# Decoder layer in float32 on one core: the drain and tail of the last group written out on their own

**Profile.** The page is one execution under the profiler, slowest core; times in us unless marked ns, Lnnn a source line. Parts: engine busy times, 40 slices in busy tenths (PEclk is TensorE's granted clock), DMA queues, the critical chain, the costliest instruction groups (busy, mean ns, idle before and its releaser), DMA issues.

```text
span 573.8 us, 9786 instructions
## 1 busy us (share of the span) xinstructions
PE 546.9 (95%) x3284; PEld 483.1 (84%) x3284; DVE 392.4 (68%) x727; ACT 326.2 (57%) x955; POOL 135.9 (24%) x201
## 2 busy tenths in 40 slices
PE   8999999999999999979999999999999999998565
PEld 6888888889888888968888888898888888897464
DVE  5588676744868997543667887655467888635783
ACT  3767767566566656445666656556557666554200
POOL 4543393530100035220000005323000004423111
PEclk9999999999999999988999999999999999999785
DMA  8897552221222322133122322132122222200001
GB/s 254 279 356 287 188 190 91 74 86 65 72 75 74 111 74 74 38 113 106 43 74 74 111 74 74 38 96 92 70 75 75 74 73 74 94 19 2 0 1 37
DMA packets 42836, 55.63 MB, mean 97 GB/s; under 512 B 3329, under 2 KB 26273, under 8 KB 42657
## 3 DMA queue, kind: packets, MB, share of 16 engines
q1 hardware_dynamic: 42784, 54.97, 29.4%
HBM read 44.45 MB, written 12.61 MB: 99 GB/s over the span
## 4 chain that ended last, share of the span: by engine, by line
PE 90%; issue 4%; DVE 4%; ACT 1%; DMA 0%; POOL 0%; DVEq 0%; ACTq 0%; POOLq 0%
PE bank_s L906 10%; PE bank_q L856 5%; PE bank_q L858 5%; PE bank_o L856 5%; PE bank_q L857 5%; PE bank_o L858 5%; PE bank_v L858 5%; PE bank_o L857 5%; PE bank_v L856 5%; PE bank_v L857 5%; PE bank_k L856 5%; PE bank_k L858 5%; PE bank_k L857 5%; PE bank_x L974 3%; PE bank_c L915 3%
## 5 line engine op out<-in xcount | busy, mean ns | idle before, releaser
L391 POOL TENSOR_TENSOR shared<-ctx_T 128x256 f32<-128x256 f32 (+7 forms) x128 | 67.3, 560 | 234.0 <-DVE ln L664 161.3
L476 ACT ACTIVATE probs<-bank_s,neg_max 128x128 f32<-128x128 f32 x256 | 90.5, 368 | 55.7 <-DVE neg_max L607 55.7
L631 DVE TENSOR_TENSOR v_sb<-bank_c,v_sb 128x512 f32<-128x512 f32 x64 | 44.2, 691 | 63.7 <-PE bank_c L917 63.6
L623 DVE TENSOR_TENSOR probs_lo<-probs,probs_hi 128x512 fp32r<-128x512 f32 x64 | 51.1, 799 | 37.1 <-ACT probs_hi L484 36.9
L856 PE MATMUL bank_o<-wo_hi,vals_hi 128*128 128x256 f32 x256 | 72.2, 282 | 0.9 <-DVE vals_lo L635 0.9
L858 PE MATMUL bank_o<-wo_hi,vals_lo 128*128 128x256 f32 x256 | 71.7, 280 | 0.0
L857 PE MATMUL bank_o<-wo_lo,vals_hi 128*128 128x256 f32 x256 | 71.7, 280 | 0.0
L906 PEld LDWEIGHTS bank_s<-arena 128*128 128x128 f32 x512 | 65.4, 191 | 3.2
L494 ACT ACTIVATE vals_hi<-v_sb 128x512 fp32r<-128x512 f32 x64 | 40.3, 629 | 48.8 <-DVE v_sb L631 46.2
L906 PE MATMUL bank_s<-arena 128*128 128x128 f32 x512 | 67.4, 274 | 0.0
L607 DVE TENSOR_REDUCE neg_max<-bank_s 128x4 f32<-128x512 f32 x64 | 44.1, 689 | 33.9 <-PE bank_s L906 33.4
(11 more groups left out here) (115 smaller groups left out, 1288.9 us busy)
## 6 DMA issues: line engine op xcount, KB each, us to landing
w_hi<-split_weights SPq DMA_DIRECT2D x48, 256.0 KB, 2.6
w_lo<-split_weights SPq DMA_DIRECT2D x48, 256.0 KB, 2.9
w_raw<-in_L_attn_w_qkv SPq DMA_DIRECT2D x32, 128.0 KB, 3.2
split_weights<-w_hi SPq DMA_DIRECT2D x16, 256.0 KB, 3.0
split_weights<-w_lo SPq DMA_DIRECT2D x16, 256.0 KB, 3.3
arena<-in_x SPq DMA_DIRECT2D x8, 256.0 KB, 4.2
shared<-in_L_attn_w_qkv SPq DMA_DIRECT2D x8, 256.0 KB, 4.1
shared<-in_L_attn_w_o SPq DMA_DIRECT2D x8, 256.0 KB, 4.7
```

The lines of the kernel that those rows point to most:

```text
L391: last = nc.gpsimd.tensor_tensor(o, k_i, k_j, ALU.mult)
L476: last = nc.scalar.activation(probs[:, b], bank_s[:, b * SEQ:(b + 1) * SEQ], ACT.Exp, bias=neg_max[:, h % 2, b:b + 1], accum_out=row_sum[: ...
L623: nc.vector.tensor_tensor(probs_lo[:, h % 2], probs[:, :, :], probs_hi[:, h % 2].bitcast(F32), ALU.subtract).then_inc(probs_lo_ready, 1)
L631: nc.vector.tensor_tensor(v, bank_c[:, :], v, ALU.mult).then_inc(vals_ready, 1)
```

**Starting point.**

| what | us |
|---|---|
| time, median of 3 runs | 573.87 (573.75 to 574.62) |
| the profiled execution's own time | 575.63 |
| its span in the trace | 573.8 |
| TensorE busy in 510 to 520 us | 10.00 of 10.00 |
| TensorE's first ones matmul on the probabilities of head 13 in the chain of waits | 517.37 |
| one convolution of one head at the full clock (six matmuls of 144 columns) | 0.74 |
| end of the last output product of attention | 532.56 |
| last addition to y ends, then the last store begins | 571.3 |

**Task.**

```python
x = x + attention(layernorm(x), w_qkv, w_o)              # 16 sequences, 128 tokens, 256 channels; 16 heads of 128
x = x + gated_conv(ctx, ctx, layernorm(x), ssm_kernel, D)
x = x + layernorm(x) @ binarize(weight).T + bias

# attention: values[k] = (sum over q of probs[q, k]) * v[k]
scores = einsum('bhqd,bhkd->bhqk', q, k) / sqrt(128)
probs = softmax(scores)
values = einsum('bhqk,bhkd->bhkd', probs, v)
# gated_conv: channels seen as 16 heads x 8; the convolution runs along the sequence
kv = einsum('bhil,bhjl->bijhl', k_, v_)
y = causal_convolution(kv, ssm_kernel) + kv * D
out = einsum('bijhl,bhil->bjhl', y, q_)
```

**Modification.** The last group gets convolutions 8 and 9 at slots of its own, and the scores of head 15. The call `group("after", ...)` is replaced by a `tail` on each engine, with several banks in place of `bank_x`, other orders on ScalarE, VectorE and GpSimd, semaphores by halves, and `warm` (matmuls of ones, 512 columns each, whose results nobody reads) between the steps on TensorE. In the group loops the tests on `kind == "after"` go away, and the branch of the last step is new.

```diff
-    SPILL = {(h // 2, 1 + h % 2 * 2): ("conv", CH // 2 + h) for h in range(CH // 2)}
+    SPILL = {(h // 2, 1 + h % 2 * 2): ("late", CH // 2 + h) for h in range(CH // 2)}
-            "after": {**SPILL, (5, 0): ("ln2", 0), (5, 1): ("ln2", 1), (10, 0): ("back", 0), (10, 1): ("back", 1),
-                      (11, 0): ("ln3", 0), (11, 1): ("lin", 0), (12, 0): ("ln3", 1), (12, 1): ("lin", 1)}}
+    LATE = 10
+    OWN_LAST = {(7, 0): ("ctx", 0), (8, 0): ("ctx", 1)}
+    for h, at in enumerate([(12, 2), (12, 3), (13, 1), (14, 0), (14, 2), (14, 3), (15, 0), (15, 1), (15, 2), (15, 3)]):
+        OWN_LAST[at] = ("conv", h)
+    USES = {"first": {**OWN, (6, 2): ("lin_w", 0)}, "middle": {**OWN, **FORMER}, "last": {**OWN_LAST, **FORMER}}
...
+        def tail_bank(n):
+            return [bank_qk[0], bank_qk[1], bank_v, bank_x, bank_qk[0], bank_qk[1]][n - LATE]
...
 @block.gpsimd
+            def tail(g):
+                products("tail", g, 3)
+                for k in (1, 2):
+                    for s in range(2):
+                        power(k, g - 1, s)
+                pool.wait_ge(ln_ready[2], 2 * g)
+                for s in range(2):
+                    add_bias("tail", g, s)
...
 @block.scalar
+                    if t == HEADS - 1 and last:
+                        probs_high(g + 1, -2)
                     read_bank(kind, g, (t, 3))
...
+            def tail(g):
+                vals_high(g, -3)
+                read_conv(10)
+                exps(g, -1)
+                vals_high(g, -2)
+                probs_high(g, -1)
+                read_conv(11)
+                read_conv(12)
+                read_conv(13)
+                vals_high(g, -1)
+                read_conv(14)
+                read_conv(15)
+                read_ln2(0, bank_s)
+                read_ln2(1, bank_c)
+                ln3_high(0, bank_s)
+                ln3_high(1, bank_c)
...
 @block.vector
-            def finish(g):
-
-                weigh(g, -3)
+            def tail(g):
+
                 row_inverse(g, -2)
                 divide(g, -2)
-                vals_low(g, -3)
+                weigh(g, -3)
                 probs_low(g, -2)
                 row_max(g, -1)
+                vals_low(g, -3)
                 weigh(g, -2)
                 row_inverse(g, -1)
                 divide(g, -1)
                 probs_low(g, -1)
                 weigh(g, -1)
                 vals_low(g, -1)
-                for s in range(2):
-                    sum_x2(g - 1, s)
-                    x2_moments(g - 1, s)
+
+                sum_x2(g - 1, 0, True)
+                x2_moments(g - 1, 0)
+                sum_x2(g - 1, 1, True)
                 ln_normalise(1, g - 1, x2, 0)
+                x2_moments(g - 1, 1)
+                mixing_piece("tail", g, ("mul", 0, 0))
                 ln_normalise(1, g - 1, x2, 1)
-                for piece in [("mul", 0, 0), ("mul", 0, 1), ("mul", 0, 2), ("mul", 1, 0), ("mul", 1, 1), ("mul", 1, 2),
+                for piece in [("mul", 0, 1), ("mul", 0, 2), ("mul", 1, 0), ("mul", 1, 1), ("mul", 1, 2),
                               ("add", 1, 0), ("add", 1, 1), ("add", 1, 2)]:
...
+                sum_x3(0, bank_v)
+                moments(0)
+                sum_x3(1, bank_qk[0])
                 ln_normalise(2, g - 1, x2, 0)
...
+                moments(1)
+                ln3_low(0, bank_s)
                 ln_normalise(2, g - 1, x2, 1)
...
+                ln3_low(1, bank_c)
+                sum_y(0, bank_qk[1])
+                sum_y(1, bank_x)
...
 @block.tensor
+                    if t == HEADS - 1 and last:
+                        scores(g, t)
                     write_bank(kind, g, (t, 3))
+
+            def tail(g):
...
+                late_conv(10)
+                late_conv(11)
+                column_sums(g, -2)
+                output_product("tail", g, -3)
+                late_conv(12)
+                late_conv(13)
+                column_sums(g, -1)
+                output_product("tail", g, -2)
+                late_conv(14)
+                output_product("tail", g, -1, True)
+                late_conv(15)
+                pe.wait_ge(probs_ready, END)
+                warm(6)
+                turn_ln2(0, bank_s)
+                pe.wait_ge(vals_ready, END)
+                warm(10, bank_c)
+                turn_ln2(1, bank_c)
+                pe.wait_ge(tail_conv_read, CH - LATE)
+                warm(4, bank_v)
+                sum_up(g, 0, bank_v).then_inc(tail_sum, 1)
+                pe.wait_ge(mix_ready, 2 * (g - 1) + 1)
+                back_to_tokens(range(2, NB), bank_qk[0]).then_inc(tail_sum, 1)
+                warm(10)
+                turn_ln3(0, bank_s)
+                warm(4, bank_c)
+                last_linear(0, bank_qk[1])
+                turn_ln3(1, bank_c)
+                warm(4, bank_x)
+                last_linear(1, bank_x)
```

More of the change, by code:

```diff
@@ L76, in bank_turn @@
         return before + order.index(use) + 1
+    END, SEEN = GROUPS * HEADS, bank_turn("last", LAST, ("conv", LATE - 1))
     def runs(kind, h):
-        return {"first": h >= 0, "middle": True, "last": True, "after": h < 0}[kind]
+        return kind != "first" or h >= 0
     ctx = ExitStack()
@@ L137, in decoder_layer @@
         gated = as_gated(shared[:, 0:PRODUCTS])
-        GATED = {"middle": [gated, gated], "last": [gated, gated], "after": [gated, as_gated(arena[:, :])]}
+        GATED = {"middle": [gated, gated], "last": [gated, gated], "tail": [gated, as_gated(arena[:, :])]}
         x2 = sb("x2", [NB, DM])
@@ L206, in decoder_layer @@
         y_biased = sem("y_biased")
+        tail_conv, tail_conv_read, tail_att = sem("tail_conv"), sem("tail_conv_read"), sem("tail_att")
+        tail_ln2, tail_ln2_read, tail_sum = sem("tail_ln2"), sem("tail_ln2_read"), sem("tail_sum")
+        tail_x3, tail_ln3, tail_hi, tail_lo = sem("tail_x3"), sem("tail_ln3"), sem("tail_hi"), sem("tail_lo")
+        tail_lin, tail_y = sem("tail_lin"), sem("tail_y")
         consts_ready, pad_zeroed, pad_ready = sem("consts_ready"), sem("pad_zeroed"), sem("pad_ready")
@@ L285, in store_y @@
                 for s in range(2):
-                    sp.wait_ge(x_read, bank_turn(kind, g, ("lin", s)))
+                    if kind == "tail":
+                        sp.wait_ge(tail_y, s + 1)
+                    else:
+                        sp.wait_ge(x_read, bank_turn(kind, g, ("lin", s)))
                     sp.dma_start(out_dram[p, :, 2 * s:2 * s + 2], y[:, 2 * s:2 * s + 2]).then_inc(y_free, 16)
@@ L350, in _ @@
             group("last", LAST, True)
-            store_y("after", GROUPS)
+            store_y("tail", GROUPS)
             sp.wait_ge(y_free, 32 * GROUPS + 16)
@@ L384, in products @@
                     pool.wait_ge(x_written, bank_turn(kind, g, ("conv", QH - 1)))
+                elif kind == "tail":
+                    pool.wait_ge(x_written, bank_turn("last", LAST, ("conv", 2 * QH - 1)))
                 else:
-                    pool.wait_ge(x_written, bank_turn(kind, g, ("conv", CH // 2)) - 1)
+                    pool.wait_ge(x_written, bank_turn(kind, g, ("late", CH // 2)) - 1)
                 for d in range(CI):
@@ L397, in add_bias @@
                     pool.wait_ge(y_free, 32 * (g - 1) + 16)
-                pool.wait_ge(x_read, bank_turn(kind, g, ("back", s)))
+                if kind != "tail":
+                    pool.wait_ge(x_read, bank_turn(kind, g, ("back", s)))
                 nc.gpsimd.tensor_tensor(y[:, 2 * s:2 * s + 2], x2[:, 2 * s:2 * s + 2],
@@ L427, in group @@
                         power(1, g - 1, 1)
-                    if t == 11 and kind != "after":
+                    if t == 11:
                         products(kind, g, 0)
-                    if t == 12 and kind != "first":
-                        for s in range(2):
[L432 to L435, removed]
+                    if t == 12:
+                        if kind != "first":
+                            power(2, g - 1, 0)
+                            power(2, g - 1, 1)
                         products(kind, g, 1)
-                    if t == 13 and kind in ("middle", "last"):
+                    if t == 13 and kind != "first":
                         add_bias(kind, g, 0)
                         add_bias(kind, g, 1)
-                    if t == 14 and kind != "after":
+                    if t == 14:
                         products(kind, g, 2)
+            def tail(g):
[6 more added lines that the diff above has]
+                    add_bias("tail", g, s)
             power(0, 0, 0)
@@ L450, in _ @@
             group("last", LAST, True)
-            group("after", GROUPS, True)
+            tail(GROUPS)
         @block.scalar
@@ L509, in read_bank @@
                     o, i = ctx_T[:, n].rearrange("p h b i -> p b h i"), b_h_i
-                elif what == "conv":
+                elif what in ("conv", "late"):
                     if n == 0 and kind != "first":
@@ L537, in group @@
```

(154 more changed lines are left out.)

2 lines of the change are left out of this document (removed).

**Outcome.** The edit saved 1.2% of the run time.

The changed kernel took 567.97 us in the median of five runs (564.64 to 568.79), the kernel before 573.87 (571.83 to 574.62): a ratio of 0.9877, with a 95% interval of 0.9843 to 0.9912. The time is 1.4 us above the range that was forecast, and 4.7 us above the forecast itself. Yet the profiled execution of the changed kernel has a span of 563.1 us, and its own time is 564.9. The five times stand in two bunches: 564.64 and 564.90 at a mean granted clock of 0.999, and 567.97, 568.57 and 568.79 at 0.994.

The account below looks back on a forecast made before the run. TensorE was taken as full up to 520 us, then a chain through all engines sets the end. Gains of 3.7 + 0.8 + 6.4 = 10.9 us gave 563.0, plus 0.3 for stores: 563.3 us, range 561.3 to 566.5.

Parts of the forecast that it names:

- the drain: Last heads up to the first addition to x2: new order adds x2's first half at about 529.0, not 532.65; 3.7 us.
- to the first gating multiplication: After x2: first half normalised before the second half's moments, so gating multiplications start at about 534.2, not 538.95.
- to the first addition to x3: Gating to layer norm 3: one normalisation now stands between the multiplications; VectorE's sums end near 549.0, not 553.1.
- to the last addition to y: From layer norm 3: full clock, separate banks and quicker normalisation shrink 17.0 to about 10.6 us; 6.4 us gained.
- The 0.3 us set aside for stores closer together: At the kernel's end: 0.3 us added to 563.0 because two stores come closer together.
- The strongest way to slower: Tail: clock falls anyway, 38 ones matmuls take 16 us in TensorE's order, time near 575 us; slower had chance 0.02.

**Why the prediction missed, and what it had right.**

The forecast was 563.3 us, 561.3 to 566.5; 567.97 was measured. The change was forecast to bring 10.9 us; it brings 8.5, and in the kernels as they stand that gain lies in a scatter of 4 to 6 us which the forecast did not see: 5.9 us between the medians of the first five executions of each, 8.9 between those of 6 later ones of the changed kernel and 17 of the kernel before. The missing microseconds of the drain alone, 2.3, would have left the forecast at 565.6, inside its range; what put the median outside is that three of the five executions of the changed kernel had TensorE's clock fall at a loop's edge ahead of the change. Those three took 567.97 to 568.79 us at a mean clock of 0.994, the two without it 564.64 and 564.90 at 0.999; the fall is read from a later trace of an execution at 0.994.

**The main cause of the measured gain** is the tail of the last group. There TensorE was nearly idle for long stretches and ran at half clock (0.50 in 540 to 545 us and again in 560 to 570 in the trace of the kernel before), and its steps, through one PSUM bank, alternated with those of the other engines. With the loop over the middle groups written out in both kernels, so that this edge stands ahead of the change in neither, the kernel before takes 570.26 us and the changed one 561.70, 8.56 us less. Ones matmuls alone, put into the old tail, give 566.17, so 4.1 us of it is TensorE's clock, whose mean rose from 0.978 to 0.996; the other 4.5 us are banks and orders. Taken out of the new tail they cost 3.45 us (565.15 at a mean of 0.982, against 1.0), which agrees in kind and nearly in size.

**Where those microseconds lie.** The traces of the two kernels with the loop written out, set against the row maximum that both have near 457 us (457.01 before, 457.45 after), give the time of each stage, and the trace of the old tail with ones matmuls (its own maximum at 457.43) splits them. All columns are us:

| stage | before | before, with ones matmuls | after | forecast gain | measured gain |
|---|---|---|---|---|---|
| drain: row maximum to first addition to x2 | 69.79 | 69.83 | 68.47 | 3.65 | 1.32 |
| to the first gating multiplication | 6.31 | 6.32 | 5.22 | 1.1 | 1.09 |
| to the first addition to x3 | 14.65 | 14.15 | 14.69 | -0.3 | -0.04 |
| to the last addition to y | 17.01 | 13.60 | 11.01 | 6.4 | 6.00 |

**The step that failed: the drain.** The forecast said that, step by step, the new order adds the first half of x2 3.65 us earlier, because VectorE is slowed less by GpSimd, divides head 14 sooner, and the last high part of the values no longer waits for a convolution's read. It is 1.3 us earlier; the mechanism was right in kind and the size was wrong. VectorE was indeed quicker. The traces of the two kernels as they stand share a reduction of row maxima ahead of the change, at 462.80 us before and 460.55 after. Counted from it, the row maximum of the last head came 0.95 us earlier (57.86 in place of 58.81 us). Yet the ones matmuls on that head's probabilities came 0.3 us later (63.71 in place of 63.41): what was gained had been lost between the two. The rows put the loss on ScalarE (kernel after, in order of time, the row maximum on VectorE and then ScalarE):

```profile
518.41 0.68 DVE L671 TENSOR_REDUCE neg_max<-bank_s 128x4 f32<-128x512 f32 x1
519.07 0.62 ACT L522 ACTIVATE vals_hi<-v_sb 128x512 fp32r<-128x512 f32 x1
519.59 0.40 ACT L591 ACTIVATE conv<-bank_q 128x288 f32<-128x288 f32 x1
519.88 0.37 ACT L504 ACTIVATE probs<-bank_s,neg_max 128x128 f32<-128x128 f32 x1
...
522.25 0.63 ACT L522 ACTIVATE vals_hi<-v_sb 128x512 fp32r<-128x512 f32 x1 [0.86 <-PE bank_o L954]
522.79 0.61 ACT L512 ACTIVATE probs_hi<-probs 128x512 fp32r<-128x512 f32 x1
```

The maximum was ready at 519.1, but the exponentials began at 519.88, behind the high part of head 13's values and a convolution's read: 0.8 us. The high part of head 14's values, next in ScalarE's order, had its input at 521.46 and began at 522.25; the high part of the last probabilities, whose input was ready at 522.32, stood behind it and began at 522.79: 0.5 us. And the last high part of the values, with its input, a multiplication of VectorE begun at 525.10, ready at about 525.8, began at 526.52: 0.7 us. Both late high parts of the values waited for the same thing. There is only one buffer `vals_hi`, and its reader, the output product of the head before, has to be through first; those products ended at 522.17 and 526.44:

```profile
ACT vals_hi L522 <- PE bank_o L954: 3.1, 2, 2.2
```

(waits of the kernel after, 518 to 560 us: in total 3.1 us, twice, at most 2.2; a part of each wait is one for the values themselves). The three delays add up to 2.0 of the 2.3 us that are missing, as an estimate from the chain. That two buffers, or another order on ScalarE, would give them back was not tried.

**The step that failed unseen: the starting point.** The durations came from one trace, whose execution took 575.63 us, and the gain was taken off the median of other executions, 573.87; that executions of one kernel differ ahead of the change was put at nothing. Both kernels have a loop's jump back at 253 us. In all four traces of them TensorE stands still there for 2.1 to 3.6 us; in three of the four the granted clock then fell to half for several microseconds. Two traces of the changed kernel, one without the fall (span 563.1) and one with it (566.2), are 3.0 us apart ahead of the change, 2.4 of it at this edge, and equal behind it. The length of the stall does not decide it: in the trace without the fall TensorE stood still for 2.3 and 1.0 us, in the other for 2.1 and 0.9. The trace used for the forecast had the fall. This is why its absolute times came out within 0.3 us although the drain was 2.3 us too short: the fall, 2.25 us, was in the trace before and not in the one after, and the two errors cancelled. In the medians of five executions they did not, since three of the changed kernel's five were at the lower clock. With the loop written out, which takes the edge away, the changed kernel took 561.70 us in place of 567.04, and all four executions were within 0.7 us.

By the Trainium skill, "TensorE: Matmul & The Clock Gate", section "What's actually happening", the same kernel can spend more or fewer matmuls at the low clock from one execution to the next; the page counts them at a kernel's start. These runs show the like in the middle of one, with mean clocks of 0.994 to 1.0 for one program. The Trainium skill, "Runtime: NRT & Kernel Launch", section "Instruction fetch mechanics", says that a taken branch to code that is no longer at hand has to fetch it first; the stall of TensorE and ScalarE at the jump, gone when the loop is written out, agrees with it, though no run here shows the fetch itself or separates it from the loop's other work.

**What was right.** The gating multiplications start 1.09 us sooner against their input, as forecast (1.1), since the first half is normalised before the second half's moments. The tail's last stage was forecast to shrink from 17.0 to 10.6 us and took 11.01. Of its 6.0 us the old tail with ones matmuls already has 3.4; of the other 2.6, the first normalisation, no longer beside GpSimd's addition of the bias, takes 0.74 instead of 1.66 us; that the rest is the transposes and additions that several banks let overlap is argued from the order of the rows, not tried. The 0.3 us set aside for stores closer together was not needed: from the start of the last addition to the end of the span it is 3.2 us in both traces. The strongest way to slower, that the clock falls all the same and the ones matmuls then stand in TensorE's way, did not happen: the clock stayed at 1.00 from 520 us to the last matmul, so a row of ten ones matmuls took 2.43 us and not 4.2, inside waits of TensorE.

**What to carry to other kernels.**

Before durations of one trace are subtracted from a median, look at the granted clock of the whole span, not only where the change acts, and at the executions' spread: set both traces against one instruction ahead of the change, and if they differ there, remove the cause in both kernels and compare those. In a tail where TensorE waits for other engines, price its steps at the clock it will have: here matmuls that fill its waits are worth 3.5 to 4.1 us of the 38 between the drain and the last addition. When an order is changed, walk the chain through buffers' readers and through each engine's own order as well as through inputs; a single buffer, or an instruction that stands ahead, can hold what the new order sets free.

**What the runs showed of the hardware.**

A jump back over a group's code stalled TensorE for 2.1 to 3.6 us and ScalarE for 2.3 to 2.5 us, some 3.6 us of the whole. In some executions TensorE's clock then fell to half, in others not, behind stalls of nearly the same length; the fall cost another 1.6 to 2.4 us. Writing out this loop of two passes took the kernel from 567.04 to 561.70 us. A tail with half clock in it also scattered: the kernel before with its loop written out spread over 3.0 us, and with ones matmuls in its waits over 0.7, in four executions each. Two normalisations on VectorE (128x256 each) took 1.66 us beside GpSimd's addition of 128x512, and 0.74 us without it.
